# Edge stage of two graph-attention layers: three passes over the edges become one loop of 20-step chunks

### Which function is being tuned?

```python
def _tconv(x, src, dst, edge_attr, Wq, bq, Wk, bk, Wv, bv, We, Ws, bs):   # H = 4, C = 64
    q = (x @ Wq + bq).reshape(n, H, C)
    k = (x @ Wk + bk).reshape(n, H, C)
    v = (x @ Wv + bv).reshape(n, H, C)
    e = (edge_attr @ We).reshape(-1, H, C)
    kj = k[src] + e
    vj = v[src] + e
    logits = jnp.einsum('ehc,ehc->eh', q[dst], kj) / np.sqrt(C)
    m = jax.ops.segment_max(logits, dst, num_segments=n)
    ex = jnp.exp(logits - m[dst])
    denom = jax.ops.segment_sum(ex, dst, num_segments=n)
    a = ex / (denom[dst] + 1e-16)
    agg = jax.ops.segment_sum(vj * a[:, :, None], dst, num_segments=n)
    return agg.reshape(n, H * C) + x @ Ws + bs
h = relu(_tconv(xn, ...)); y = _tconv(h, ...)
```

### What does the change do?

`logits`, `seg_max` and `aggregate` become one function, `edges`, with one loop over chunks of 20 steps. VectorE makes k + e and v + e for two steps at a time, keeps vj in a ring of 40 in SBUF, and takes the maximum chunk by chunk: the chunk's logits are transposed, scanned forward and backward with a carry from chunk to chunk, and transposed back; the accumulator of the block that is open across a chunk's border is rescaled by the exponential of the old maximum less the new. The aggregation runs 36 steps behind in the same loop: ScalarE scales vj (four 64-wide copies and one of the four weights), TensorE multiplies by the one-hot, VectorE adds it to the accumulator, times a flag that is 0 where a block begins. VectorE makes the aggregation's one-hot with one comparison for ten steps; ScalarE keeps the other one-hot, that of the q product. The projections write q one block further on in the array that the accumulator shares. `plan` also stores the penalties of the scans in DRAM and makes the flags. `nodes` and `finish` read the accumulator in its new order (64 sums and a weight per head).

```diff
-    z.NT += -(z.NT + z.NB - 1) % 16
+    z.NT += -(z.NT + z.NB - 1) % 40
...
             sp.wait_ge(s_key, 48)
+            sp.wait_ge(s_r0, 16)
+            sp.dma_start(r0[:, :], g.r0D.partition_broadcast(P)).then_inc(s_bb, 16)
+            sp.wait_ge(s_w, 1)
+            for o, t in enumerate((kp, kn)):
+                sp.dma_start(g.penD.rearrange("(p u) k e -> p u k e", p=P)[:, :, o, :], t[:, :].rearrange("p (u e) -> p u e", e=P)).then_inc(s_pst, 16)
+                sp.dma_start(g.whD[o, :].rearrange("(p u) -> p u", p=P), wh[:, o, :]).then_inc(s_pst, 16)
+            sp.wait_ge(s_pst, 64)
...
+def edges(nc, z, g, layer, a):
+    NS, NCH = z.NS, z.NS // T
+    with Stage(nc, f"edge{layer}") as st:
...
+        kv = st.sb("kv", [P, HT, 2 * D])
+        kj = st.sb("kj", [P, 2, 2, D])
+        vj = st.sb("vj", [P, RV, D])
+        prod = st.sb("prod", [P, 2, 2, D])
+        Lc = st.sb("Lc", [P, 2, H, 32])
+        oh = st.sb("oh", [P, 2, HT, P])
+        w = st.sb("w", [P, 4, A])
+        ps = st.ps("ps", [P, 4, 2 * D])
+        pa = st.ps("pa", [P, 2, 2 * D])
+        pm = st.ps("pm", [P, 2, 2 * D])
+        MT, MTr, ET, FM = pm[:, 0, 0:P], pm[:, 0, P - 1::-1], pm[:, 1, 0:P], pm[:, 0, D:D + H]
...
+        def chunks(eng, chunk, after=2):
+            for c in range(4):
+                chunk(c, c % 2, c // 2, None)
+            with eng.Fori(2, NCH // 2) as i:
+                kept = chunk(2 * i, 0, i, None)
+                chunk(2 * i + 1, 1, i, kept)
+            for c in range(NCH, NCH + after):
+                chunk(c, c % 2, c // 2, None)
+        def main(c):
+            return not isinstance(c, int) or c < NCH
+        def lagged(c, j):
+            return not isinstance(c, int) or 0 <= c * T + j - LAG < NS
+        def closed(c):
+            return not isinstance(c, int) or 0 < c <= NCH
...
+        @block.gpsimd
+        def _(pool):
+            def chunk(c, p, u, kept):
+                for j in range(T):
+                    h = j // HT
+                    if main(c):
+                        if j % HT == 0:
+                            need(pool, s_vj, (c - 1) * HT + (h + 1) * (HT // 2))
+                            nc.gpsimd.tensor_copy(ix[:, h, :], g.srcS[:, bass.ds(c * T + j, HT)]).then_inc(s_ix, 1)
+                            pool.wait_ge(s_ix, 2 * c + h + 1)
+                            pool.sem_inc(s_step, 1)
+                        if j % 2 == 0:
+                            need(pool, s_vj, c * HT + j // 2 - 4)
+                            pool.sem_inc(s_step, 1)
+                        nc.gpsimd.indirect_dma_start(
+                            out=kv[:, j % HT, :], out_offset=None, in_=g.kvD,
+                            in_offset=bass.IndirectOffsetOnAxis(ap=ix[:, h, j % HT:j % HT + 1].bitcast(U32), axis=0),
+                        ).then_inc(s_kv[j % HT], 16)
+            chunks(pool, chunk)
+        @block.scalar
+        def _(act):
+            act.wait_ge(s_np, 1)
+            def keyed(half, u, h):
+                act.wait_ge(s_kb[h], 16 * u + 16)
+                need(act, s_pe, (half - 1) * HT)
+                nc.scalar.activation(oht[:, h, :], kb[:, h, :], ACT.Abs, bias=npart[:, 0:1]).then_inc(s_far, 1)
+                act.wait_ge(s_far, half + 1)
+                nc.scalar.activation(oht[:, h, :], oht[:, h, :], ACT.Relu, bias=g.ones[:, 0:1], scale=-1.0).then_inc(s_oht, 1)
+            keyed(0, 0, 0)
+            def chunk(c, p, u, kept):
+                for j in range(T):
+                    if j == 4 and main(c):
+                        keyed(2 * c + 1, c, 1)
+                    if j == 9 and closed(c):
+                        act.wait_ge(s_dl, c)
+                        nc.scalar.activation(fe[:, :], dl[:, :], ACT.Exp, scale=C ** -0.5).then_inc(s_fe, 1)
+                    if j == 14 and (not isinstance(c, int) or c + 1 < NCH):
+                        keyed(2 * c + 2, c + 1, 0)
+                    if j == 15 and closed(c):
+                        act.wait_ge(s_et, c)
+                        nc.scalar.activation(ex[:, 1 - p, :, 0:T], ET.rearrange("p (h s) -> p h s", h=H)[:, :, 0:T], ACT.Exp, scale=C ** -0.5).then_inc(s_ex, 1)
+                    if lagged(c, j):
+                        n = c * T + j - LAG
+                        x, slot = (p if j < 16 else 1 - p), (p * T + j + 4) % RV
+                        k = (j + 4) % T
+                        if j == 16:
+                            act.wait_ge(s_ex, c)
+                        need(act, s_ape, n - 3)
+                        if j % 2 == 0:
+                            act.wait_ge(s_vj, c * HT + j // 2 - LAG // 2 + 1)
+                        for h in range(H):
+                            nc.scalar.activation(w[:, j % 4, h * CA:h * CA + C], vj[:, slot, h * C:(h + 1) * C], ACT.Copy,
+                                                 scale=ex[:, x, h, k:k + 1])
+                        nc.scalar.activation(w[:, j % 4, :].rearrange("p (h k) -> p h k", h=H)[:, :, C], ex[:, x, :, k], ACT.Copy).then_inc(s_w, 1)
+            chunks(act, chunk)
+        @block.tensor
+        def _(pe):
+            pe.wait_ge(s_we, 16)
+            pe.wait_ge(s_init, 1)
+            def chunk(c, p, u, kept):
+                for j in range(T):
+                    s = c * T + j
+                    if main(c):
+                        if j % HT == 0:
+                            blocks = table(nc, pe, g.tab[0:1, bass.ds(z.NSP + s, HT)], z.NB - 1)
+                        pe.wait_ge(s_ea[j % HT], 32 * c + 16 * (j // HT) + 16)
+                        need(pe, s_prod, c * HT + j // 2 - 1)
+                        for k in range(2):
+                            nc.tensor.matmul(ps[:, j % 4, 0:D], ea[:, j % HT, k, :], We[:, k, :], start=(k == 0), stop=(k == 1))
+                        if j % HT == 0:
+                            pe.wait_ge(s_oht, 2 * c + j // HT + 1)
+                        nc.tensor.matmul(ps[:, j % 4, D:2 * D], oht[:, j // HT, (j % HT) * P:(j % HT + 1) * P],
+                                         g.q[:, bass.ds(blocks[j % HT], 1), 0:D].rearrange("p o d -> p (o d)"), start=True, stop=True).then_inc(s_pe, 1)
+                    if closed(c):
+                        if j == 5:
+                            pe.wait_ge(s_red, c * HT)
+                            nc.tensor.transpose(MT, Lc[:, 1 - p, :, :].rearrange("p h s -> p (h s)"), g.ident[:, :]).then_inc(s_mt, 1)
+                        if j == 11:
+                            pe.wait_ge(s_D, c)
+                            need(pe, s_ex, c - 1)
+                            nc.tensor.transpose(ET, Df[:, :], g.ident[:, :]).then_inc(s_et, 1)
+                        if j == 15:
+                            pe.wait_ge(s_Y, c)
+                            nc.tensor.matmul(FM, g.ones[:, :], Ym[:, :], start=True, stop=True).then_inc(s_fm, 1)
+                    if lagged(c, j):
+                        n = c * T + j - LAG
+                        if j % HT == 6:
+                            pe.wait_ge(s_oh, 2 * c - (2 if j < HT else 1))
+                        pe.wait_ge(s_w, n + 1)
+                        need(pe, s_acc, n - 1)
+                        par = 1 if 6 <= j < 16 else 0
+                        nc.tensor.matmul(pa[:, j % 2, 0:A], oh[:, par, (j + 4) % HT, :], w[:, j % 4, :], start=True, stop=True).then_inc(s_ape, 1)
+            chunks(pe, chunk)
+        @block.vector
+        def _(dve):
+            nc.vector.tensor_scalar(npart[:, :], g.part[:, :], -1.0, None, ALU.mult).then_inc(s_np, 1)
+            n0 = [0]
+            def link(ins):
+                n0[0] += 1
+                ins.then_inc(s_vinit, 1)
+                dve.wait_ge(s_vinit, n0[0])
+            link(nc.vector.memset(Lc[:, :, :, :], 0.0))
+            link(nc.vector.memset(X[:, :], -FAR))
+            link(nc.vector.memset(Y[:, :], -FAR))
+            link(nc.vector.memset(R[:, :], -FAR))
+            for h in range(H):
+                link(nc.vector.tensor_scalar(mask4[:, h:h + 1], g.part[:, :], float(32 * h), None, ALU.is_equal))
+            nc.vector.memset(dl[:, :], 0.0).then_inc(s_init, 1)
+            def onehot(m, par):
+                need(dve, s_ape, HT * m - HT)
+                nc.vector.tensor_tensor(oh[:, par, :, :], g.free[:, :].unsqueeze(1).to_broadcast([P, HT, P]),
+                                        g.relS[:, bass.ds(m * HT, HT)].unsqueeze(2).to_broadcast([P, HT, P]), ALU.is_equal).then_inc(s_oh, 1)
+            def add(c, j, b):
+                n = c * T + j - LAG
+                dve.wait_ge(s_ape, n + 1)
+                need(dve, s_acc, n)
+                at = g.acc[:, bass.ds(b, 1), :].rearrange("p o n -> p (o n)")
+                nc.vector.scalar_tensor_tensor(out=at, in0=at, scalar=g.flag[:, bass.ds(n, 1)], in1=pa[:, j % 2, 0:A],
+                                               op0=ALU.mult, op1=ALU.add).then_inc(s_acc, 1)
+            def reduce(c, p, q):
+                s = 2 * q
+                dve.wait_ge(s_prod, c * HT + q + 1)
```

(154 more changed lines are left out.)

343 lines of the change are left out of this document (49 added, 294 removed).

### Where does the old version spend its time?

One profiled execution on the slowest core, in us unless ns is written; L12 is line 12 of the kernel. 1 busy time (PEld: TensorE's weight loads), 2 busy tenths in 40 slices (PEclk: granted clock), 3 DMA queues, 4 the chain that ended last, 5 costly groups with the idle time before them and its releaser, 6 DMA issues. The chain is left out here.

```text
span 5505.3 us, 100584 instructions
## 1 busy us (share of the span) xinstructions
PE 4291.5 (78%) x18184; PEld 3323.4 (60%) x18185; DVE 3869.6 (70%) x9462; ACT 1622.2 (29%) x3397; POOL 2798.7 (51%) x3446
## 2 busy tenths in 40 slices
PE   3977999999997488877999999999478853149980
PEld 2546877787776366633878787787356643126650
DVE  4446888888887788864888898888688887212222
ACT  0121211121211488821212222122178851013320
POOL 1014666666665477700666666666277754430015
PEclk9989999999999799989999999999699985579995
DMA  3468999999999466644999999999566653522225
GB/s 90 137 221 284 360 361 353 357 359 362 353 356 301 147 235 234 231 135 143 361 357 355 359 368 352 360 359 365 167 219 235 232 171 100 185 91 65 64 79 154
DMA packets 868599, 1378.56 MB, mean 250 GB/s; under 512 B 92069, under 2 KB 702437, under 8 KB 840134
## 3 DMA queue, kind: packets, MB, share of 16 engines
q1 hardware_dynamic: 401926, 556.03, 31.5%
q0 software_dynamic: 154544, 502.26, 26.0%
q10 hardware_dynamic: 312080, 319.73, 16.8%
HBM read 1027.26 MB, written 350.41 MB: 250 GB/s over the span
## 5 line engine op out<-in xcount | busy, mean ns | idle before, releaser
L829 PE MATMUL logits_ps<-logits_We,logits_ea 112*128 112x256 f32 x7040 | 1875.4, 389 | 198.7 <-DVE logits_prod L853 173.0
L782 POOL DMA_INDIRECT logits_kv<-kvD,logits_ix x1760 | 1670.2, 949 | 654.0 <-issue 466.4
L829 PEld LDWEIGHTS logits_ps<-logits_We,logits_ea 112*128 112x128 f32 x7040 | 1353.4, 194 | 450.6 <-DVE logits_prod L853 219.6
L848 DVE TENSOR_TENSOR logits_kvj<-logits_kv,logits_ps 128x512 f32<-128x512 f32 x1760 | 1183.5, 678 | 371.4 <-DMA vjD<-logits_kvj 321.9
L832 PE MATMUL logits_ps<-acc,logits_oht 128*128 x3520 | 1075.7, 387 | 0.1
L1058 PE MATMUL agg_ps<-agg_w,agg_oh 128*128 128x260 f32 x3520 | 844.2, 393 | 175.2 <-DVE acc L1073 140.1
L795 ACT ACTIVATE logits_far<-logits_kb,logits_npart 128x1024 f32<-128x1024 uint8 x220 | 252.7, 1148 | 2148.0 <-issue 1018.7
L1007 POOL TENSOR_TENSOR agg_w<-agg_vb,L 128x256 f32<-128x256 f32 x1100 | 763.8, 724 | 227.0 <-PE agg_ps L1058 136.9
L1058 PEld LDWEIGHTS agg_ps<-agg_w,agg_oh 128*128 128x128 f32 x3520 | 612.0, 189 | 407.3 <-DVE acc L1073 260.2
L832 PEld LDWEIGHTS logits_ps<-acc,logits_oht 128*128 128x128 f32 x3520 | 686.8, 195 | 100.5 <-issue 1.5
L853 DVE TENSOR_TENSOR logits_prod<-logits_kvj,logits_ps 128x256 f32<-128x256 f32 x1760 | 724.7, 412 | 0.0
(11 more groups left out here) (228 smaller groups left out, 2862.9 us busy)
## 6 DMA issues: line engine op xcount, KB each, us to landing
vjD<-logits_kvj ACTq DMA_DIRECT2D x220, 1024.0 KB
agg_vb<-vjD SPq DMA_DIRECT2D x220, 1024.0 KB
logits_ea<-ea_t_dram SPq DMA_DIRECT2D x1760, 112.0 KB
logits_kv<-kvD,logits_ix POOLq DMA_INDIRECT x1760, 6.1
logits_kb<-relD SPq DMA_DIRECT2D x220, 128.0 KB
kvD<-nodes_kvs ACTq DMA_DIRECT2D x98, 256.0 KB, 2.2
xsD<-mix_zr POOLq DMA_DIRECT2D x27, 512.0 KB, 17.0
exp_xr<-xsD SPq DMA_DIRECT2D x108, 128.0 KB
```

The source lines that it names most:

```text
L782: nc.gpsimd.indirect_dma_start(out=kv[:, j, :], out_offset=None, in_=g.kvD, in_offset=bass.IndirectOffsetOnAxis(ap=ix[:, h, j % HT:j % HT ...
L829: nc.tensor.matmul(ps[:, j % HT, 0:D], ea[:, j, c, :], We[:, c, :], start=(c == 0), stop=(c == 1))
L848: nc.vector.tensor_tensor(kvj[:, j // HT, j % HT, :, :], kv[:, j, :].rearrange("p (w d) -> p w d", w=2), ps[:, j % HT, 0:D].unsqueeze(1).t ...
```

### How long did it take before?

| | us |
|---|---|
| median of three runs | 5,509.65 |
| the profiled execution's own time | 5,507.05 |
| its span (first to last instruction) | 5,505.3 |
| logits of layer 1, 880 steps | 470 to 1,760 |
| segment maximum of layer 1 and stage changes | 1,760 to 1,857 |
| aggregation of layer 1, 880 steps | 1,857 to 2,350 |
| final addition of even and odd accumulator | 13.4 |
| TensorE, VectorE, ScalarE, GpSimd busy, of the span | 78%, 70%, 29%, 51% |
| mean granted clock of TensorE | 0.906 |

### Faster or slower?

The edit cost 9.7% of the run time.

The kernel after took 6,048.89 us (median of 8 runs, 6,036.43 to 6,059.33) against 5,509.98 for the kernel before on the same chip: ratio 1.0974, 95% interval 1.096 to 1.0988. It is 539 us slower, and the time forecast was 5,360.

What follows compares the result with a forecast made beforehand. TensorE and VectorE, about equal, bound the loop at 40 us a chunk: 1,795 us a layer, 95 less than before. 5,510 - 190 + 30 for planning = 5,350, stated as 5,360 us, range 5,180 to 5,570.

Steps and rivals of the forecast that it cites:

- Work per engine: Merged loop, per chunk of 20 steps: TensorE 37.8 us and VectorE 37 us, two equal engines.
- The scans and their helpers: VectorE's scans of a chunk and their small helpers, in the merged loop: an estimated 3.3 us a chunk.
- ScalarE at most 1.7 us a step: ScalarE's scalings, one small copy and the keys' one-hot in the merged loop: at most 1.7 us a step.
- The scans come in one burst that I expect to starve TensorE for 2 us a chunk, so 40 us: VectorE's scans in the merged loop: TensorE starved 2 us a chunk, making a chunk 40 us and a layer 1,795 us.
- a way to the other side: VectorE's waits on its own results and register loads not hidden: 44 us a chunk, 5,690 us; slower given 0.27.
- The one-hot on VectorE, at 0.30 us a pair: Aggregation's one-hot on VectorE: estimated 1.48 us per ten steps, 0.30 us per pair of steps.
- The removed passes: Each layer loses vj's store and reload, the segment maximum's pass (about 100 us) and the accumulator's addition (13 us).
- The planning, said to cost 30 us more: Extra stores in the planning, outside the merged loop: about 30 us in all.

### Why was the prediction wrong?

The forecast was 5,360 us with a range of 5,180 to 5,570; the measured time is 6,048.89. The main cause is a wait in ScalarE's program. Once a chunk ScalarE computes one small exponential, of the old maximum less the new, and that stands ahead of the scaled values of step 9. It waits for the last result of VectorE's scan burst. In the trace ScalarE stood there 12.1 us of every chunk (1,061.2 us over 88 chunks of 20 steps), and TensorE then stood 2.9 us for step 9's values. It did so while its clock was down: that had fallen to 1.2 GHz a microsecond after an earlier stop of 2.55 us, for VectorE, which was loading block numbers into registers, and it came back only some 13 us later. With this one wait moved three steps later, and its reader one pair later, and nothing left out, the kernel took 5,607.65 us: 421 of some 535 us by which it was slower on that chip went. The stop for VectorE's loads stayed, and the clock was back within 4 us of it. A chunk lost 3.2 us of TensorE's idle time and 2.1 us of its busy time.

Point by point:

- Work per engine: right. The forecast gave TensorE 37.8 us and VectorE 37 us in a chunk of 20 steps. VectorE measured 0.783 x 49.0 = 38.4 us busy; each addition took 477 ns where 417 had been taken over from the kernel before, which is 1.2 us a chunk. The scans and their helpers, forecast at 3.3 us, took 4.4 by their means, some 3.2 with the overlap of their records. TensorE, with the wait moved and all block-number loads left out, was busy 0.908 x 40.9 = 37.1 us at a clock of 0.99.
- ScalarE at most 1.7 us a step, and so never in the way: right in its work (0.575 x 49.0 / 20 = 1.41 us busy a step), wrong in the conclusion. Its place in the order of waits mattered, not its load. The forecast never read where ScalarE's program waits for VectorE.
- "The scans come in one burst that I expect to starve TensorE for 2 us a chunk, so 40 us": this step failed. The chunk took 49.0 us. TensorE was idle 8.6 us of it, where the forecast had 2: 2.9 for ScalarE's late values, 3.2 for VectorE's additions, and 2.6 in its own register loads. The lower clock, which the forecast didn't price, added some 3.3 us (busy 40.4 us at a clock of 0.89 against the 37.1 at 0.99). The burst's own work was sized well; what waited behind it was not.
- Register loads: the forecast named them only as a way to the other side, together with VectorE's waits on its own results, at 44 us a chunk and 5,690 us (by its own sum 44 us a chunk makes about 5,700). VectorE's waits on its own results cost next to nothing (8.9 us in 1,000, 0.4 a chunk). The loads on VectorE cost 2.5 us each where they show. Left out of the changed kernel, they gave 192 us; left out after the wait was moved, 125 us. Those on TensorE, not considered at all, gave some 149 us more; the profile puts two thirds of their time down to a multiplication of VectorE's (35.6 of 52.9 us in 1,000). With the wait moved and all these loads out the kernel took 5,342.82 us, a chunk 40.9 us: the forecast's 40 us was that of a kernel without these three costs.
- The one-hot on VectorE, at 0.30 us a pair: sized right (a comparison of 1,280 columns took 1,481 ns against an estimate of 1,480). With nine tenths of it left out the kernel took 5,886.56 us, 142 us less, so it isn't free, and isn't why the kernel is slower.
- The removed passes: right. The store and reload of vj, the segment maximum's pass and the final addition are gone, and the traffic fell from 1,378.56 to 919.99 MB. The planning, said to cost 30 us more, starts the edge work 14 us later.
- The range was too narrow on its upper side for a loop in which five engines wait for each other in a fixed order; the forecast summed busy times and gave the coupling one term of 2 us. Even its own rival, at 5,690 us, lay outside it.

Not settled: what each of the stops costs alone, since they overlap (left out or moved one at a time, the wait and VectorE's loads gave 421 and 192 us, together 546), and why VectorE stops twice where the loop turns, 2.0 us a chunk, with no table to load. The kernel after wasn't run on the chips of the experiments; its time there is taken from the ratio 1.0974.

### What carries over to other kernels?

When stages are merged into one software-pipelined loop, list for each engine which wait of its program stands ahead of work that another engine needs soon; a result that arrives once a chunk must be asked for late, behind the work that doesn't need it. Two edited numbers gave 421 us here, more than leaving out any operation did. Count register loads from tables as time of the engine that makes them: ten numbers stopped VectorE 2.5 us, and they show in the profile as "issue" or, where another engine happens to finish just before, under that engine's name. A stop of the same length each time (2.74 to 2.77 us from product to product, 21 times) is a sign of that; which semaphore the program asks for at that place decides. And where two engines are nearly equal in load, price a stop of TensorE with the half clock that follows it, not with its idle time alone.

### What did the runs show of the hardware?

- Ten block numbers loaded into registers stopped VectorE for 2.52 us, with "issue" as the only releaser, and with the loads left out that wait fell from 63.5 us in 1,000 to 1.1 ahead of the additions (16.4 us of such time stood ahead of another operation there, where the loop turns or the block number is worked out). That is some 0.25 us a number. The Trainium skill, Runtime: NRT & Kernel Launch, section Instruction fetch mechanics, gives about 200 ns a register; here the table lies in SBUF, and the time is of the same order. The same load on TensorE let an e product start 2.77 to 2.80 us after the product ahead of it, and left out, the gap was gone.
- In one chunk of the kernel after, from 1,042 to 1,062 us, TensorE stopped for 2.55 us and again for 2.94 us; the granted clock was 0.64 in the row from 1,046 us, 0.50 (1.2 GHz) in the two rows from 1,050 to 1,058 us, and 1.00 from 1,062 us. The fall came after the first stop and ahead of the second. With ScalarE's once-a-chunk wait moved three steps later, a stop of 2.44 us alone was followed by 0.57 in the 4 us behind it and 1.00 after that; with VectorE's loads out as well, a stop of 2.10 us on TensorE's own loads by 0.57 in 4 us.
- The loop's body is longer, and the queue named instruction (q14) moved 250 packets (2.05 MB) against 34 (0.28 MB) before; from 700 to 1,700 us, with no change of stage, it moved 52 against none. Whether this is what stops VectorE for some 2 us where the loop turns was not tried.
